# Tail of a three-layer decoder: normalising the last two pairs together, and ranking pair 5 ahead of pair 6

**Trace summary.** One profiled execution on the slowest core, in us unless ns is written; L12 is line 12 of the kernel. 1 busy time (PEld: TensorE's weight loads), 2 busy tenths in 40 slices (PEclk: granted clock), 3 DMA queues, 4 the chain that ended last, 5 costly groups with the idle time before them and its releaser, 6 DMA issues.

```text
span 394.4 us, 10145 instructions
## 1 busy us (share of the span) xinstructions
PE 308.0 (78%) x3449; PEld 204.1 (52%) x3458; DVE 261.1 (66%) x665; ACT 195.4 (50%) x388; POOL 253.5 (64%) x363
## 2 busy tenths in 40 slices
PE   2969777777888999998688888687888941399993
PEld 0334434334656666666464444344544630399993
DVE  5548745576999899999355546476677556077872
ACT  3747856432556555655335535644554730155551
POOL 7875344156699889999996764676752655034543
PEclk9989989976999999999999989999999985599997
DMA  6039999200577887832113999334000101245110
GB/s 173 16 125 265 354 324 315 65 15 0 160 182 201 175 217 159 219 46 23 19 15 44 248 333 312 124 134 178 28 12 18 56 28 67 81 138 141 45 30 4
DMA packets 69186, 50.19 MB, mean 127 GB/s; under 512 B 36093, under 2 KB 50816, under 8 KB 69136
## 3 DMA queue, kind: packets, MB, share of 16 engines
q1 hardware_dynamic: 54960, 21.18, 22.7%
q10 hardware_dynamic: 12672, 25.20, 20.7%
q0 software_dynamic: 1504, 3.16, 2.4%
HBM read 28.48 MB, written 21.50 MB: 127 GB/s over the span
## 4 chain that ended last, share of the span: by engine, by line
PE 48%; DVE 16%; issue 13%; POOL 9%; ACT 8%; DMA 2%; SPq 0%; POOLq 0%; ACTq 0%; DVEq 0%
PE pair_banks L628 28%; PE work_bank L628 8%; DVE biased L1200 5%; PE pair_banks L631 4%; ACT xn L975 4%; PE small_bank L631 3%; PE work_bank L631 3%; DVE pair_banks L1222 2%; POOL biased L455 2%; DVE rowmax L1215 2%; DVE att L1246 2%; DVE rowsum_inv L1240 1%; POOL q_lane L432 1%; PE small_bank L628 1%; ACT outT L1022 1%
## 5 line engine op out<-in xcount | busy, mean ns | idle before, releaser
L1016 ACT ACTIVATE probs<-pair_banks 128x1024 f32<-128x1024 f32 x96 | 97.9, 1024 | 63.6 <-PE pair_banks L631 37.8
L455 POOL TENSOR_TENSOR biased<-biased,rowmax 128x1024 f32<-128x1024 f32 x32 | 60.5, 1897 | 19.0 <-DVE rowmax L1207 18.8
L628 PE MATMUL work_bank<-probs,vaug 128*32 128x128 f32 x1472 | 52.4, 286 | 1.4 <-DVE vaug L1185 1.2
L1215 DVE TENSOR_REDUCE rowmax<-pair_banks 128x8 f32<-128x1024 f32 x32 | 38.9, 1216 | 14.1 <-PE pair_banks L628 13.9
L628 PEld LDWEIGHTS work_bank<-probs,vaug 128*32 128x32 f32 x1472 | 39.2, 114 | 16.2 <-issue 9.1
L1200 DVE TENSOR_TENSOR biased<-pair_banks,bias_in 128x1024 f32<-128x1024 f32 x32 | 38.8, 1214 | 9.1 <-PE pair_banks L628 5.7
L521 POOL DMA_INDIRECT out<-biased x23 | 22.6, 983 | 33.2 <-DVE biased L1351 31.0
L628 PE MATMUL pair_banks<-k_lane,qT 32*128 32x512 f32 x256 | 39.2, 683 | 4.8 <-DVE biased L1200 3.5
L628 PE MATMUL pair_banks<-q_lane,kT 32*128 32x512 f32 x256 | 40.1, 699 | 1.6 <-DVE biased L1200 1.2
L631 PEld LDWEIGHTS pair_banks<-ident,biased 128*128 128x128 f32 x256 | 29.6, 148 | 18.7 <-issue 13.6
L1207 DVE TENSOR_REDUCE rowmax<-biased 128x8 f32<-128x1024 f32 x32 | 38.9, 1214 | 0.5
(11 more groups left out here) (193 smaller groups left out, 563.2 us busy)
## 6 DMA issues: line engine op xcount, KB each, us to landing
routed_rows<-cleared SPq DMA_DIRECT2D x8, 1028.0 KB, 15.5
routed_rows<-cleared ACTq DMA_DIRECT2D x8, 1028.0 KB, 6.8
bias_in<-in_w SPq DMA_DIRECT2D x16, 256.0 KB, 8.8
biased<-routed_rows SPq DMA_DIRECT2D x23, 128.5 KB, 2.1
ctx_in<-in_ctx SPq DMA_DIRECT2D x8, 128.0 KB, 6.1
att_scratch<-att SPq DMA_DIRECT2D x16, 64.0 KB, 5.1
att_rows<-att_scratch SPq DMA_DIRECT2D x16, 64.0 KB, 4.2
x_sb<-in_x SPq DMA_DIRECT2D x1, 640.0 KB, 5.1
```

Of the source, the lines that this page charges most:

```text
L455: nc.gpsimd.tensor_tensor(v, v, rowmax[:, b % 2, 8 * half:8 * half + 8].unsqueeze(2).to_broadcast([128, 8, S]), ALU.subtract).then_inc(s_s ...
L628: return nc.tensor.matmul(o, lhsT, rhs, start=start, stop=stop, **kw)
L1016: nc.scalar.activation(probs[:, b % 2, 2 * half:2 * half + 2, :], pair("exp", b, half), ACT.Exp, scale=1.0 if layer(b) == CROSS else SCALE ...
L1215: nc.vector.tensor_reduce(peak, banks.rearrange("p g (h k) -> p (g h) k", k=S), AX.X, ALU.max).then_inc(s_mfree, 1)
```

**Starting point.**

| what | value |
|---|---|
| time, median of 3 runs (lowest to highest) | 393.76 us (393.67 to 398.44) |
| profiled execution: its own time / its span | 396.11 us / 394.4 us |
| busy: TensorE, VectorE, ScalarE, GpSimd | 78%, 66%, 50%, 64% |
| granted TensorE clock, 310 to 318 us / 324 to 329 us / 341 to 345 us / 355 to 390 us | 1.00 / 0.50 / 0.50 / 1.00 |
| TensorE busy, 329 to 341 us | 0.40 us of 12.00 |
| last operation of the tile table (VectorE) | starts at 331.30 us, 0.21 us |
| chain: products of the first expert tile / of one from 355 us on | 3.42 us / 1.79 us |
| first load of routed rows issued / first transposition of a loaded tile | 338.46 us / 340.60 us |

**Reference program.**

```python
# x: (16, 128, 128); ctx: (16, 128, 128); bias: (16, 16 heads, 128, 128)
x = x + self_attention(layernorm(x))                      # causal, q = k = v, 16 heads of 8
x = x + cross_attention(layernorm(x), ctx, bias, ...)     # 16 heads, bias added to the scores
x = x + ffn(layernorm(x), ...)

def ffn(x, ...):
    hn = ln(x, ln1_g, ln1_b)
    x = x + (attention(hn @ wq + bq, hn @ wk + bk, hn @ wv + bv) @ wo + bo)
    hn2 = ln(x, ln2_g, ln2_b).reshape(-1, 128)            # 2048 tokens
    logits = hn2 @ gate_w + gate_b                        # 8 experts
    idx = argmax(logits, axis=-1)                         # one expert per token
    mid = relu(einsum('th,ehf->etf', hn2, w1) + b1)
    y = einsum('etf,efh->eth', mid, w2) + b2
    return x + y[idx, arange(2048)].reshape(x.shape)
```

**Change tried.** The power -1/2 of pairs 6 and 7 is taken in one GpSimd instruction on four values, and VectorE normalises both pairs; the separate inversion, shift and ScalarE normalising of pair 6 are gone. TensorE ranks pair 5 ahead of the transpositions of pair 6. VectorE reads the ranks of pair 5 and places its rows ahead of the logits of pair 6, and reads the ranks of pair 6 and places its rows ahead of the choice of pair 7. GpSimd scatters pair 5 ahead of the row sums of pairs 6 and 7.

```diff
-        tail_vareps = sb("tail_vareps", [128, 2])
+        tail_vareps = sb("tail_vareps", [128, 2, 2])
 # GpSimd
-                pool.wait_ge(s_lxn if j < NPAIRS - 1 else s_txn, j + 1 if j < NPAIRS - 1 else 1)
+                pool.wait_ge(s_lxn if j < NPAIRS - 2 else s_txn, j + 1 if j < NPAIRS - 2 else j - NPAIRS + 3)
             def tail_inverse():
                 pool.wait_ge(s_tve, 1)
-                nc.gpsimd.tensor_tensor(last_rstd[:, (NPAIRS - 1) % 2, :], tail_vareps[:], minus_half[:, 0:2],
-                                        ALU.pow).then_inc(s_trstd, 1)
+                nc.gpsimd.tensor_tensor(last_rstd[:], tail_vareps[:],
+                                        minus_half[:].rearrange("p (i s) -> p i s", i=2), ALU.pow).then_inc(s_trstd, 1)
             route_rows(4)
-            last_inverse(6)
+            tail_inverse()
+            route_rows(5)
             rows_sum(6)
-            tail_inverse()
             rows_sum(7)
-            for j in range(5, NPAIRS):
-                route_rows(j)
+            route_rows(6)
+            route_rows(7)
 # TensorE
-                if g < NPAIRS - 1:
+                if g < NPAIRS - 2:
                     pe.wait_ge(s_lxn, g + 1)
                 else:
-                    pe.wait_ge(s_txn, 1)
+                    pe.wait_ge(s_txn, g - NPAIRS + 3)
             gate(5, "late0")
-            last_transposes(6)
             claim("small")
             rank(5, "small")
+            last_transposes(6)
             last_transposes(7, "last1")
 # ScalarE
             take_attT(47, "late1")
-            last_normalise(6)
             take_hn2T(6)
 # VectorE
-                nc.vector.tensor_scalar(tail_vareps[:], last_meanvar[:, (NPAIRS - 1) % 2, :, 1], EPS, None,
+                nc.vector.tensor_scalar(tail_vareps[:], last_meanvar[:, :, :, 1], EPS, None,
                                         ALU.add).then_inc(s_tve, 1)
-            def tail_normalise():
-                i = (NPAIRS - 1) % 2
+            def tail_normalise(j):
                 dve.wait_ge(s_trstd, 1)
                 for s in range(2):
-                    last = nc.vector.tensor_scalar(rows_out[:, B - 2 + s, 0:D], y_sb[:, B - 2 + s, :],
-                                                   last_meanvar[:, i, s, 0:1], last_rstd[:, i, s:s + 1],
+                    n = 2 * j + s
+                    last = nc.vector.tensor_scalar(rows_out[:, n, 0:D], y_sb[:, n, :],
+                                                   last_meanvar[:, j % 2, s, 0:1], last_rstd[:, j % 2, s:s + 1],
                                                    ALU.subtract, ALU.mult)
                 last.then_inc(s_txn, 1)
             choose(5)
-            tail_normalise()
+            tail_normalise(6)
+            tail_normalise(7)
             count(5)
+            read_ranks(5, "small")
+            place_rows(5)
             take_logits(6)
             choose(6)
-            read_ranks(5, "small")
-            place_rows(5)
             count(6)
             take_logits(7, "last1")
-            choose(7)
             read_ranks(6, "late1")
             place_rows(6)
+            choose(7)
             read_ranks(7, "spare1")
             place_rows(7)
             tile_table("spare1")
```

**Estimate beforehand.** GpSimd was taken to set the end in the changed stretch: its last scatter would start 2.7 us earlier, the table staying off the path, so 393.76 - 2.7 = 391.1 us, range 389.7 to 392.7.

**Outcome.** Run time went down by 0.81%.

The changed kernel took 390.66 us, the median of 20 runs, beside 394.12 us for the kernel before in as many: 0.9919 of it, with a 95% interval of 0.9894 to 0.9944. A later set of 6 runs on one chip gave 392.06 us against 394.49 us, 0.9967 (0.9927 to 1.0006). The change is a gain of about 0.8% in the first set, and in the second one too small to be told from none.

What follows compares the result with a forecast made beforehand.

Steps and rivals of the forecast that it cites:

- Six scatters become four: GpSimd's tail queue: four scatters left where six began at 327.63 us, the last starting near 331.4 instead of 334.08 us.
- Pair 5's positions: VectorE reads pair 5's ranks near 322.1 us, positions stand at about 322.6, GpSimd's first scatter starts near 323.4.
- The power for two pairs: On GpSimd after pair 4's scatters: one power of 0.72 us instead of two inversions and a scalar shift.
- pair 6's positions: Should be there by 326.5 us, so GpSimd scatters pair 6 from about 327.4, behind two row sums of 0.72 us each.
- The forecast gain of 2.7 us at the last scatter: On GpSimd, the last scatter starts near 331.4 us instead of 334.08, 2.7 us earlier.
- Nothing else changes: Expert tiles: nothing else of them changes, so the time is 393.76 - 2.7 = 391.1 us.
- The way to the other side: TensorE leaves idling at 0.50 clock; two more tiles held there cost 3.3 us, ending at 394.4; over 2% slower: chance 0.01.

**Why the prediction was right, and where it was not.**

**The cause.** The change gains because the two scatters of pair 5 are issued while the data of pairs 6 and 7 are still on their way, instead of heading a queue of six behind pair 6's choice. Counted from the start of pair 4's first scatter, pair 5's first scatter starts at 6.15 us instead of 10.73, and the last of all at 15.12 us (14.56 in a second trace) instead of 17.18: 2.06 and 2.62 us earlier, and the first transposition of a loaded tile with it, 2.03 and 2.71 us earlier. With only the order of the lists of TensorE, VectorE and GpSimd changed the last scatter started at 15.96 us, 1.22 us earlier; with only the single power and VectorE's normalising, 0.66 us earlier. The order is the larger half: its trace had TensorE's lower clock when pair 6 was transposed (two transpositions took 0.66 us), as the trace before and the first of the change had, while the power's trace had the higher one (0.42 us), which if anything favours the power. The two add up to 1.88 us, near the whole, but with one trace each and unlike clocks the sum is no proof that nothing else is at work.

**Six scatters become four.** It was forecast that GpSimd would start the first of the last four scatters about when it had started the first of six, and that their spacing of some 1.26 us would make the difference. Right in the main: four scatters were left, 1.26 to 1.29 us apart, behind a first start at 11.30 us (10.74 in the second trace) where six had begun at 10.73 and 10.5 us was forecast.

**Pair 5's positions.** They were forecast to be late for the order in VectorE's list, and they were: in the kernel before, TensorE's last product of these ranks ended at 322.74 us and VectorE read them at 326.23 us. Forecast for the first scatter was 323.4 us, which is 6.5 us behind pair 4's. Measured were 6.15 us, and 6.95 with the order alone. The power for two pairs, put at 0.72 us, took 1.05 us; it did not matter, as GpSimd then stood idle for 2.73 us.

**The step that missed: pair 6's positions.** They were put at 326.5 us, 9.6 us behind pair 4's first scatter, so that the row sums would release the scatter of pair 6. Measured were 10.49 and 9.93 us, and GpSimd waited 1.41 and 0.85 us for them. The mechanism behind the forecast held, but a term was left out: GpSimd's two row sums, moved behind pair 5's scatters, now stand beside VectorE's choice and counts of pair 6 and hold them. The last step of the choice and the counts took 0.66, 0.63 and 0.62 us in one trace, and the counts 0.75 and 0.64 in another. With the row sums cut to 4 of 128 columns, which leaves the rest of the residual out of these rows, the two counts took 0.16 us each, pair 6's positions were there at 9.08 us, and the last scatter started at 13.71 us. That trace and the first one of the change had the same low clock at pair 6's transpositions and reached the last step of pair 6's choice at the same 7.94 us, so between them the contention costs 1.41 us at the last scatter. In the second trace of the change the clock was still high there, which brought that step 0.30 us earlier, and only the counts were held; that is how it lost 0.56 us less. The forecast gain of 2.7 us at the last scatter came out at 2.06 and 2.62 us; that the second lies so near the forecast is luck, since the hold that was left out was in part made up by that clock, and by positions that without the hold come sooner than forecast, 9.08 against 9.6 us.

The Trainium skill, page "SBUF — State Buffer", section "Who interferes with whom", states that a VectorE instruction with two inputs in SBUF contends with a GpSimd instruction that reads SBUF. The traces agree: before the change a count beside a row sum of 0.73 us took 0.75 us instead of 0.16, and in the second trace of the change the reading of the ranks, which has one input in PSUM, took 0.16 us in the middle of the sums. The lines before the change:

```profile
312.99 0.19 DVE L1298 TENSOR_TENSOR counts<-counts,onehot 128x8 bf16<-128x8 bf16 x1
313.21 0.73 POOL L500 TENSOR_TENSOR rows_out<-x_sb,y_sb 128x256 f32<-128x256 f32 x1
313.21 0.75 DVE L1299 TENSOR_TENSOR counts<-counts,onehot 128x8 bf16<-128x8 bf16 x1
```

**Nothing else changes.** It was forecast that the stage of the expert tiles would stay as it was. Over six traces it took 48.45 to 50.15 us, with no relation to the length of TensorE's idle stretch ahead of it; 1.38 of these 1.70 us fall in its first two tiles, in which the granted clock rose sooner or later. Both traces of the change gained there beyond the tail, 0.83 and 0.59 us, but with the short row sums the same stage lost 0.37 us, so the forecast is not refuted and the gain there is not shown to be the change's. The stretch before the tail varies as well: pair 4's first scatter started between 315.11 and 318.83 us. Spreads of this size are enough to account for two sets of runs that gave 0.9919 and 0.9967, though no run shows that they do. That 390.66 us came within 0.5 us of the 391.1 forecast is in part luck: that set gained 3.46 us, more than the 2.06 to 2.62 us that the traces show in the tail, and the second set gave 392.06 us. It is the traces, not the times, that separate the halves of the change.

**The way to the other side.** Two more tiles at the lower clock would have cost the gain. In both traces of the change the clock rose a little sooner than before: the first tile's products took 3.12 and 3.20 us against 3.42, the second's 1.79 against 1.87. In others this cost was in part real: the second tile took 2.70 us with the order alone, 2.44 with the short row sums and 2.34 with the power alone.

**What stays open.** In the first trace of the change the last step of VectorE's choice of pair 6 was held from 325.65 us, 0.54 us before the profile's start of the first row sum; in the second the first count from 326.56 us, 0.64 us before it. With short sums nothing was held in that place, beside the same scatter, so the sums are needed for it, but why the hold begins ahead of their recorded start is not settled. Nor is what decides, from one execution to the next, when TensorE's clock falls in the tail and rises in the expert tiles, and so how much of the first set's gain beyond the tail is the change's.

**What to carry to other kernels.**

When one engine issues a queue of transfers that everything waits for, look for members of the queue whose inputs are, or with another order could be, ready long before it starts: each one issued in an earlier idle stretch can take up to its issue time, here 1.26 us, off the end. Once they are moved, the bound passes to the producer of the next member; work that is moved into the gap, such as GpSimd's sums here, must be checked for what it holds up on VectorE. Time a change of under 1% by stretches of the trace counted from a common event, since here the work ahead of it, the same in every kernel but one, began the tail at times 3.7 us apart.

**What the runs showed of the hardware.**

A power on four values per partition took 1.05 us on GpSimd against 0.70 to 0.72 us on two, so one instruction for both pairs saves less than a whole one. A 128x8 count on VectorE grew from 0.16 us to as much as 0.75 us beside a GpSimd sum of about 0.7 us, and took 0.16 us again when the sums were short. Four 128x128 normalisings on VectorE took 1.11 us with GpSimd idle and 1.94 us beside the same sums. The granted clock of TensorE in the middle of the tail was 0.70 in one execution of the changed kernel and 1.00 in another, over the same 3 us behind pair 4's first scatter and the same instructions. Behind an idle stretch of 9.5 to 12 us TensorE started at 0.50 in all six traces, and the time from its first transposition to the end of the second tile's products varied from 6.48 to 7.86 us with the moment at which the clock rose.
